# Clearing the unseen keys of the third attention on GpSimd behind the exponent, instead of a mask matmul ahead of it

## The edit

In the third attention, the mask matmul (identity times a table of 0 and -1e30, 512 columns) ahead of the four score matmuls of each of the last two key blocks goes. Instead, GpSimd multiplies the exponents of such a block, read as int32, by a table of 1 (seen) and 0 (unseen), in place, and the value matmuls wait for it. VectorE builds the table once at the start. The costs given to the scheduler change with it: exp 220 instead of 440 ns on TensorE, a piece of 1150 ns on GpSimd, 900 instead of 600 ns for the start on VectorE; SHIFTS stays.

```diff
--- before.py
+++ after.py
@@ -42,6 +42,7 @@
 QKV = QK + P
 FF3 = 1792
 MASKED = -1e30
+SEEN = 1.0
 
 
 FINE = 32
@@ -344,8 +345,8 @@
     if kind == "exp":
         n = k[0] // 8
         key = exp_units(n)[k[1]][0][0]
-        cut = [("POOL", "cut", (k[0], key), 600)] if not late(n) and diagonal(n, key) and units_of_key(n, key)[-1] == k[1] else []
-        return [("PE", "exp", k, 440 if late(n) and diagonal(n, key) else 220), ("ACT", "probs", k, act_ns(512))] + cut
+        cut = [("POOL", "cut", (k[0], key), 1150 if late(n) else 600)] if diagonal(n, key) and units_of_key(n, key)[-1] == k[1] else []
+        return [("PE", "exp", k, 220), ("ACT", "probs", k, act_ns(512))] + cut
     if kind == "pv":
         n = k[0] // 8
         return [("PE", "pv", k, len(half_keys(n, k[1])) * int(1.1 * fp32_ns(width(n)) + 40))]
@@ -403,7 +404,7 @@
     if kind == "qm":
        return [("PE", "qm", k, 860), ("ACT", "y16", k, act_ns(512))]
     if kind in ("sel", "begin", "half_bias", "centre_in"):
-        return [("DVE", kind, (), {"sel": 650, "begin": 600, "half_bias": 70, "centre_in": 930}[kind])]
+        return [("DVE", kind, (), {"sel": 650, "begin": 900, "half_bias": 70, "centre_in": 930}[kind])]
     if kind == "centre_out":
         return [("DVE", kind, k, 800)]
     if kind == "decode":
@@ -579,7 +580,7 @@
     if name == "pv":
         step = n // 8
         key = half_keys(step, k[1])[-1]
-        ready = ("probs", (n, last_unit(step, k[1]))) if late(step) or not diagonal(step, key) else ("cut", (n, key))
+        ready = ("cut", (n, key)) if diagonal(step, key) else ("probs", (n, last_unit(step, k[1])))
         return [ready, (values(step), (step,))]
     if name == "ot":
         free = heads_free(n // NPAIR) if n % NPAIR == 0 else None
@@ -1131,6 +1132,8 @@
         late_rows = cbf[:, 2 * P:6 * P]
         late_keys = cbf[:, 6 * P:8 * P].rearrange("p (k q) -> p k q", k=2)
 
+        seen = sb("seen", [P, 2, P], I32)
+
         wp = sb("wp", [P, DC, QKV], F32)
         wd = sb("wd", [P, DC, D], F32)
 
@@ -1591,22 +1594,16 @@
                 if i == 0 and g % 2 == 0:
                     pe.wait_ge(shift_in[p % QSLOTS], 16 * (p // QSLOTS + 1))
                 bank = bank_for("exp", g, i)
-                units = exp_units(n)[i]
-                masked = late(n) and diagonal(n, units[0][0])
-                if masked:
-                    pe.matmul(bank.rearrange("p (h t) -> p h t", h=GQ), identb,
-                              late_keys[:, units[0][0] - 2 * lane(n), :].unsqueeze(1).broadcast_to((P, GQ, P)),
-                              start=True, stop=False, skip_group_check=True)
-                for key, h_, at, lo in units:
+                for key, h_, at, lo in exp_units(n)[i]:
                     mm = pe.matmul(bank[:, at:at + width(n) - lo], kt[0:SROWS, attn_of(n) % 2, g % 8, key * P:(key + 1) * P],
                                    qt[0:SROWS, p % QSLOTS, GQ * (g % 2) + h_, lo:width(n)],
-                                   start=(at == 0 and not masked), stop=True, skip_group_check=True)
+                                   start=(at == 0), stop=True, skip_group_check=True)
                 mm.then_inc(made["exp_full"], 1)
 
             def weigh(g, half_):
                 n, pp, gi, w = g // 8, g % 8 // 2, g % 2, width(g // 8)
                 keys_ = half_keys(n, half_)
-                if late(n) or not diagonal(n, keys_[-1]):
+                if not diagonal(n, keys_[-1]):
                     pe.wait_ge(made["probs"], counted("probs", g, last_unit(n, half_)))
                 else:
                     pe.wait_ge(made["cut"], counted("cut", g, keys_[-1]))
@@ -2145,6 +2142,14 @@
 
                 pool.wait_ge(made["probs"], counted("probs", g, units_of_key(g // 8, key)[-1]))
                 block_ = probs_of(g, key)[:, :, 0:P]
+                if late(g // 8):
+                    block_ = block_.bitcast(I32)
+
+                    if g == 8 * LATE and key == 0:
+                        pool.wait_ge(made["begin"], counted("begin"))
+                    most = seen[:, key - 2 * lane(g // 8), :].unsqueeze(1).broadcast_to((P, GQ, P))
+                    pool.tensor_tensor(block_, block_, most, ALU.mult).then_inc(made["cut"], 1)
+                    return
                 pool.affine_select(block_, block_, [[0, GQ], [1, P]], ALU.is_ge, zero, base=0, channel_multiplier=-1
                                    ).then_inc(made["cut"], 1)
 
@@ -2712,7 +2717,7 @@
                 dve.wait_ge(tables, 4)
                 dve.wait_ge(constants, 16)
                 then(dve.tensor_copy(cbf[:], staged))
-                dve.sem_inc(made["begin"], 1)
+                dve.tensor_scalar(seen[:], late_keys, 0.0, SEEN, ALU.is_ge, ALU.mult).then_inc(made["begin"], 1)
 
             def half_bias():
                 dve.wait_ge(weights["ffn1"], 48)
```

## What the kernel has to compute

```python
x = layernorm(x + L0_attn(x)); x = layernorm(x + L0_ffn(x))
x = layernorm(x + L1_attn(x)); x = layernorm(x + L1_ffn(x))
x = layernorm(x + L2_attn(x)); x = layernorm(x + L2_ffn(x))

# L3_attn: 32 query heads, 8 key heads, head size 16, 512 tokens, causal
q, k = rope(q), rope(k)
qg = q.reshape(b, NHKV, q_per_kv, s, HEAD_DIM)
scores = einsum('bkgqd,bkmd->bkgqm', qg, k) / sqrt(HEAD_DIM)
scores = where(causal, scores, -inf)
attn = softmax(scores, axis=-1)
out = einsum('bkgqm,bkmd->bkgqd', attn, v)
x = layernorm(x + out.reshape(b, s, HIDDEN) @ Wo)

# L3_ffn: RMS norm, 512 -> 1792 gated, 1792 -> 512
x = layernorm(x + (silu(g) * u) @ down_w.T)
```

## Where the time went without the edit

| | before |
|---|---|
| median of 3 runs | 577.91 us (577.45 to 581.87) |
| profiled execution, span of slowest core | 577.6 us (cores 561.2 to 577.6) |
| granted TensorE clock, mean of that core | 0.983 |
| TensorE matmul busy | 527.2 us (91%), 3956 matmuls |
| VectorE busy | 397.8 us (69%) |
| ScalarE busy | 312.8 us (54%) |
| GpSimd busy | 141.4 us (24%) |
| the chain that ended last | PE 52%, DVE 6%, ACT 4%, issue 4% |

### Its profile

One profiled execution on the slowest core, in us unless ns is written; L12 is line 12 of the kernel. 1 busy time (PEld: TensorE's weight loads), 2 busy tenths in 40 slices (PEclk: granted clock), 3 DMA queues, 4 the chain that ended last, 5 costly groups with the idle time before them and its releaser, 6 DMA issues.

```text
span 577.6 us, 11281 instructions; the slowest of 8 cores (561.2 to 577.6 us)
## 1 busy us (share of the span) xinstructions
PE 527.2 (91%) x3956; PEld 347.6 (60%) x3956; DVE 397.8 (69%) x1136; ACT 312.8 (54%) x676; POOL 141.4 (24%) x202
## 2 busy tenths in 40 slices
PE   3898797978898999999989999999999899999995
PEld 2897675767555566558675655645666465544442
DVE  6788855569799983365489999866788877342121
ACT  1237742676877576525449776652448987422110
POOL 7123421463232042116015332312402000000000
PEclk9999998999789999999999999999999899999999
DMA  6930076257333003005575140006373330000000
GB/s 153 254 102 30 1 220 162 74 142 212 92 101 117 3 3 131 1 1 163 171 233 166 59 148 19 3 3 186 92 251 93 76 111 2 2 1 0 1 0 36
DMA packets 57689, 52.23 MB, mean 90 GB/s; under 512 B 17698, under 2 KB 47778, under 8 KB 57506
## 3 DMA queue, kind: packets, MB, share of 16 engines
q1 hardware_dynamic: 57634, 51.52, 30.5%
HBM read 40.52 MB, written 10.75 MB: 89 GB/s over the span
## 4 chain that ended last, share of the span: by engine, by line
PE 52%; DVE 6%; issue 4%; ACT 4%; DMA 1%; POOL 1%; SPq 0%; POOLq 0%; ACTq 0%; DVEq 0%
PE ps L1732 9%; PE ps L1624 7%; PE ps L1601 7%; PE ps L1635 6%; PE ps L1657 4%; PE ps L1683 4%; PE ps L1692 2%; PE ps L1717 2%; PE ps L1747 2%; DVE peaks L2381 2%; ACT area L1922 2%; PE ps L1472 2%; PE ps L1574 2%; PE ps L1564 1%; PE ps L1570 1%
## 5 line engine op out<-in xcount | busy, mean ns | idle before, releaser
L2381 DVE TENSOR_REDUCE peaks<-ps 128x4 f32<-128x512 f32 (+2 forms) x208 | 135.7, 680 | 13.1 <-PE ps L1570 6.9
L1922 ACT ACTIVATE area<-ps 128x512 f32<-128x512 f32 x208 | 114.5, 616 | 36.5 <-PE ps L1601 34.8
L1601 PE MATMUL ps<-qt,kt 99*128 99x128 bf16 (+1 forms) x576 | 73.2, 246 | 3.2 <-ACT area L1922 1.2
L2148 POOL TENSOR_SCALAR_AFFINE_SELECT area<-area 128x512 f32<-128x512 f32 x64 | 42.2, 668 | 114.2 <-ACT area L1922 114.2
L1624 PE MATMUL ps<-area,vs 128*32 128x128 f32 (+1 forms) x1152 | 64.4, 333 | 1.2 <-POOL area L2148 0.4
L1601 PEld LDWEIGHTS ps<-qt,kt 99*128 99x128 bf16 x576 | 43.6, 99 | 34.0 <-issue 10.8
L1754 PE MATMUL ps<-ident 128*128 128x128 f32 x362 | 52.5, 288 | 5.1 <-DMA ident<-in_ident 5.1
L1754 PEld LDWEIGHTS ps<-ident 128*128 128x128 f32 x362 | 47.3, 201 | 5.6 <-DMA ident<-in_ident 5.1
L1905 ACT ACTIVATE ps<-cbf 128x512 f32<-128x512 bf16 x64 | 38.6, 611 | 16.8 <-DVE peaks L2381 9.5
L1657 PE MATMUL ps<-xt,wp 128*128 128x256 f32 x176 | 43.2, 386 | 2.1 <-ACT xt L1940 1.2
L1624 PEld LDWEIGHTS ps<-area,vs 128*32 128x32 f32 x1152 | 28.1, 110 | 26.3 <-issue 9.8
(11 more groups left out here) (264 smaller groups left out, 981.0 us busy)
## 6 DMA issues: line engine op xcount, KB each, us to landing
qt<-scr_q SPq DMA_DIRECT2D x16, 384.0 KB, 3.8
big<-in_ffn_gu SPq DMA_DIRECT2D x10, 512.0 KB, 8.6
wp<-in_attn_w SPq DMA_DIRECT2D x3, 1536.0 KB, 7.0
big<-in_ffn_w SPq DMA_DIRECT2D x1, 3072.0 KB, 12.6
wd<-in_attn_w SPq DMA_DIRECT2D x3, 1024.0 KB, 5.5
scr_q<-qp SPq DMA_DIRECT2D x16, 192.0 KB, 2.3
kt<-scr_k SPq DMA_DIRECT2D x6, 384.0 KB, 4.2
scr_q<-qp SPq DMA_DIRECT2D x16, 128.0 KB, 2.2
```

Source lines behind the costliest of these rows:

```text
L1601: mm = pe.matmul(bank[:, at:at + width(n) - lo], kt[0:SROWS, attn_of(n) % 2, g % 8, key * P:(key + 1) * P], qt[0:SROWS, p % QSLOTS, GQ * ( ...
L1922: act.activation(probs[:, at * 512:(at + 1) * 512], bank_of("exp", g, i), ACT.Exp, scale=1.0 / 16 if attn_of(g // 8) == 1 else 0.25).then_ ...
L2148: pool.affine_select(block_, block_, [[0, GQ], [1, P]], ALU.is_ge, zero, base=0, channel_multiplier=-1).then_inc(made["cut"], 1)
L2381: dve.tensor_reduce(to, blocks, AX.X, ALU.max, negate=True).then_inc(made["negmax"], 1)
```

## Timing with the edit

The kernel now needs 2.8% more time.

The kernel after takes 594.09 us (median of 5 runs) against 577.91 us: 2.8% slower, ratio 1.0279 with a 95% interval of 1.0253 to 1.0305. Runs in which one die stood at a lower clock than the other are left out of all comparisons, which leaves one and two runs for two of the experiments.

The account below looks back on a forecast made before the run. TensorE was taken to bound both stretches. Masks gone -7.0, first stretch's saving taken back +3.5, about 1.0 more there, and scheduler order +1 turned 577.9 into 576.4 us, range 569 to 587.

Parts of the forecast that it names:

- TensorE bounds both stretches of the third attention: 432-458 us (first query block) and 466-500 us (second): TensorE busy 24.16 of 26 and 33.56 of 34 us, so it bounds both.
- the masks taken out: 32 mask matmuls, 16 per stretch, at 0.22 us each: 7.0 us saved, 3.5 of it in the second stretch kept whole.
- a multiply takes 1.33 us: Each GpSimd multiply of 128x512 costs what its bias add does, 1.33 us; 16 make 21.3 us per stretch.
- The rival in the forecast: Multiply of 1.8 us overfills GpSimd by 8 us in the first stretch: 585.4 us; slower by over 1% had chance 0.33.
- the value matmuls wait for GpSimd: First stretch: value matmuls come 1.4 us or more later, taking back its 3.5 us and about 1 us more.
- the order that the scheduler finds with the new costs: Changed costs may move every engine's order, with shifts hand-fitted to the old costs: +1 us, very uncertain.
- they were said to fit: Second stretch, 466-500 us: GpSimd with the multiplies is busy 22.5 of 34 us, so they fit.
- they were said to fill GpSimd: First stretch, 432-458 us: multiplies bring GpSimd to 26.3 of 26 us, as full as TensorE.

## Afterwards

### Why the prediction was wrong

The kernel was forecast to take 576.4 us, a little less than before, and took 594.09. The main cause of the 16 us is that GpSimd's multiplies hold up VectorE. With the 32 multiplies of 128x512 (1.29 us each) done on scratch data and no engine waiting for them, the kernel took 1.0306 times the kernel before (593.7 us); in the same order without them 1.0037 times; the kernel after, where the value matmuls wait for them, 1.0279 times. That GpSimd is merely occupied is not the main cause: with each multiply replaced by 34 tiny memsets, which take GpSimd as long (38.3 against 40.5 us in all), the same order and the same wait, the kernel took 584.2 us and lost 7.7 us, with VectorE's copies still held. The instructions of VectorE that showed it were small: a copy of 128x8 from 214 ns before to 526 after and 450 with the scratch multiplies, 156 without multiplies; an operation of 128x128 with both inputs in SBUF from 285 to 620 and 643, 288 without. In the timeline of the kernel after such a copy begins 0.04 us behind a multiply and ends 0.02 us behind it, 1.25 us long, while a reduce that reads PSUM keeps its 0.68 us. The Trainium skill, page SBUF — State Buffer, section "Who interferes with whom", states this: VectorE and GpSimd share a pair of ports under an exclusive lock; copies and casts in a 2-port mode meet any GpSimd instruction, and an instruction with two SBUF inputs meets one that reads SBUF. The traces agree with both halves: under the memsets, which read nothing, two of the two-input instructions were back at 184 and 288 ns and the copies stayed at 491 and 517. The trace of the kernel before could have told it: there the copy of 128x8 took 0.63 us beside an instruction of GpSimd and ended 0.02 us behind it, and 0.13 us with GpSimd idle.

How 17.5 us more on VectorE (397.8 to 415.3) become 16 us at the end: the split of a pair's maxima is a chain of five small instructions of VectorE (copy, cast, subtract, cast, subtract), and the score matmuls for the exponent can't start before it. TensorE's longest waits in the kernel after were for the end of that chain, 6.8 us in 4 waits from 400 us on, against 0.4 us for the same line before; with the multiplies on scratch data they came to 7.7 us, with no multiplies to 0.2. With the gaps goes a lower granted clock: in 440-480 us it was 0.80 to 0.87 on the eight cores after and 0.96 to 1.00 before. With the tiny memsets it stayed at 0.96 to 1.00, and that kernel lost 7.7 us. How much of the 16 us is the clock and how much the chain stays open.

Point by point:

- Forecast: TensorE bounds both stretches of the third attention, and the masks taken out hold it for 7.0 us, of which the second stretch gives back its 3.5 whole. Only half right. TensorE was busy for 24.16 of 26 and 33.56 of 34 us, but taking the masks out of the kernel before, with nothing in their place, gave 2.3 us (0.6 to 3.9). So this term of the sum was too large by 4.7 us. That the chain through the maxima and the exponent already set much of the time is the likely reason, and isn't shown.
- Forecast: a multiply takes 1.33 us. Right: 1.288 us. The rival in the forecast, a multiply of 1.8 us that overfills GpSimd, did not occur; that its total of 585.4 us came closer than the forecast was luck, and it too was 8.7 us short.
- Forecast: the value matmuls wait for GpSimd, which takes back 3.5 us and 1 us more. Wrong in the order that was run: with the wait removed and the multiplies kept, the time was the same (1.0306 against 1.0279, intervals overlapping), and in the kernel after TensorE's matmuls never waited for GpSimd from 400 us on, its weight loads for 1.8 us. With the change run in the engine order of the kernel before, the wait was large: TensorE's matmuls waited 11.7 us for GpSimd and the kernel took 1.0469 times the kernel before.
- Forecast: the order that the scheduler finds with the new costs takes about 1 us more. It costs about 4 us by itself (no clearing at all: 1.0037 in the new order, 0.9961 in the old), but with the multiplies and their wait in place it is 1.8% faster than the old one (1.0279 against 1.0469).
- The step that failed is a term that isn't in the sum: the multiplies were charged to GpSimd's own time and to the value matmuls behind it, and for VectorE they were put at nothing. In the second stretch (466-500 us, step 5) they were said to fit because GpSimd was idle; in the first (432-458 us, step 4) they were said to fill GpSimd (26.3 of 26 us), at a price of 4.5 us for late value matmuls. The price was paid by VectorE instead, busy for 22 of 26 us in that first stretch: the multiplies alone, with nobody waiting for them, cost about 15 us (1.0306 against 1.0037).

As a sum of ratios: masks gone -0.4%, new order +0.8%, multiplies that nobody waits for +2.7%, wait for them -0.3% (nothing, within the intervals), together +2.8%.

### What to carry to other kernels

Idle time of GpSimd is no free room where VectorE is busy with copies, casts or operations on two SBUF inputs: charge a long GpSimd instruction to VectorE as well, first of all where VectorE's small instructions form a chain that TensorE waits for. Ahead of such a move, list VectorE's instructions in the stretch and count which have all inputs in SBUF. And time a work item by leaving it out before trading it: mask matmuls that held TensorE for 7 us were worth 2.3 us.

### What the runs showed of the hardware

- A row of 34 memsets of 128x1, each 98 ns long and started 34 ns apart, held up a copy of VectorE for 1.15 us, until the whole row was done, as one long instruction would; a subtraction with two SBUF inputs under another such row took 0.17 us.
- GpSimd's int32 multiply of 128x512 (1288 ns) costs what its float32 add of that size does (1317 ns in the same kernel).
- VectorE's instructions that read PSUM, the buffer of the matmul results, were not held up in the kernel after: the reduce of 128x512 stayed at 0.68 us, and the product of a PSUM with an SBUF input (L2618 before, 286 ns) at 286 ns.
